# Moving the context's key spectrum out of the correlation stage and into the front of the stage before it

### What is the reference?

```python
def _L1_attn_ref(x, Wq, bq, Wk, bk, Wv, bv, temperature):   # channel attention
    q = (x @ Wq + bq).reshape(b, h, dh, t)
    k = (x @ Wk + bk).reshape(b, h, dh, t)
    v = (x @ Wv + bv).reshape(b, h, dh, t)
    attn = jax.nn.softmax(jnp.einsum('bhdt,bhds->bhts', k, v) * temperature, axis=-1)
    return jnp.einsum('bhdt,bhts->bhds', q, attn).reshape(b, t, d)

def _L1_xattn_ref(queries, keys, values, wq, wk, wv, wo):   # correlation
    Q = (queries @ wq).reshape(Bv, Lv, H, Dh).transpose(0, 2, 3, 1)
    K = (keys @ wk).reshape(Bv, Lv, H, Dh).transpose(0, 2, 3, 1)
    V = (values @ wv).reshape(Bv, Lv, H, Dh).transpose(0, 2, 3, 1)
    corr = jnp.fft.irfft(jnp.fft.rfft(Q, axis=-1) * jnp.conj(jnp.fft.rfft(K, axis=-1)), n=Lv, axis=-1)
    top_vals, top_idx = jax.lax.top_k(corr, 5)
    w = jax.nn.softmax(top_vals, axis=-1)
    ...                                    # out = sum of V rolled by each lag, times w
    return out @ wo

x = x + _L1_attn_ref(_layernorm(x), ...)
x = x + _L1_xattn_ref(_layernorm(x), ctx_1024, ctx_1024, ...)
```

### Which lines change?

The channel stage also loads the context, the key weights and the context's Fourier matrix. After its own projections and before its head pipeline, TensorE turns the context, projects the keys and takes their spectrum, with all twelve evictions on ScalarE; TensorE waits for the last of them before the first head. `a_ctx_t` and `a_k_f` live on in SBUF across both stages. The correlation stage loads three tensors fewer and starts TensorE with x. The query projection goes to four banks and begins each group as its turned quarter is copied. Two of the four evictions of the query spectrum are now on ScalarE, and VectorE begins two products after the first half of the spectrum; GpSimd does none.

```diff
@@ channel_attention_stage, sync
+            for dst, src in ((a_ctx_in, "c_ctx"), (a_w_k, "a_wk"), (a_dft, "a_dft_ctx")):
+                sp.dma_start(dst[:], io[src]).then_inc(a_loaded, 16)
@@ channel_attention_stage, scalar, between q_t and the heads
+            for q in range(4):
+                act.wait_ge(a_turned, q + 1)
+                nc.scalar.activation(a_ctx_t[:, q * BANK:(q + 1) * BANK], banks[:, q, :], ACT.Copy).then_inc(a_ctx_ready, 1)
+            for g in range(4):
+                act.wait_ge(a_tok_done, g + 1)
...
+            for n in range(4):
+                act.wait_ge(a_f_done, n + 1)
+                nc.scalar.activation(a_k_f[:, n // 2, (n % 2) * BANK:(n % 2 + 1) * BANK], banks[:, n, :], ACT.Copy)\
+                    .then_inc(a_f_ready, 1)
@@ channel_attention_stage, tensor, before the heads
             pe.wait_ge(kv_ready, 2 * B)
             pe.wait_ge(q_ready, 4)
 
+            pe.wait_ge(a_loaded, 48)
+            turn_tiles(nc, pe, a_ctx_in, ident[:], banks, a_turned)
+            for g in range(4):
+                pe.wait_ge(a_ctx_ready, g + 1)
+                for i in range(4):
+                    t = 4 * g + i
+                    ins = nc.tensor.matmul(banks[:, 4 + g, i * D:(i + 1) * D], a_ctx_t[:, t * P:(t + 1) * P], a_w_k[:],
+                                           start=True, stop=True)
+                ins.then_inc(a_tok_done, 1)
+            pe.wait_ge(a_tok_ready, 4)
+            for n in range(4):
+                for half in range(2):
+                    ins = nc.tensor.matmul(banks[:, n, :], a_dft[:, half, n // 2, :],
+                                           a_k_tok[:, half, (n % 2) * BANK:(n % 2 + 1) * BANK],
+                                           start=(half == 0), stop=(half == 1))
+                ins.then_inc(a_f_done, 1)
+            pe.wait_ge(a_f_ready, 4)
@@ correlation_stage, loads
-        LOADS = [(ident, "ident"), (w_k, "a_wk"), (w_v, "a_wv"), (w_q, "a_wq"), (dft_x, "a_dft_x"),
-                 (dft_ctx, "a_dft_ctx"), (inverse, "a_inverse"),
+        LOADS = [(ident, "ident"), (w_q, "a_wq"), (dft_x, "a_dft_x"), (w_v, "a_wv"), (inverse, "a_inverse"),
                  (w_o, "a_wo"), (lag_iota, "a_iota"), (roll, "a_roll"), (head_cols, "a_heads")]
-            sp.dma_start(ctx_in[:], io["c_ctx"]).then_inc(ctx_loaded, 16)
@@ correlation_stage, gpsimd
-            nc.gpsimd.tensor_tensor(cross[:], q_f[:, 0, :], k_f[:, 1, :], ALU.mult).then_inc(cross_ready, 1)
@@ correlation_stage, scalar (the twelve context evictions go)
+            for n in (2, 3):
+                act.wait_ge(f_done, n + 1)
+                nc.scalar.activation(q_f[:, 1, (n % 2) * BANK:(n % 2 + 1) * BANK], banks[:, n, :], ACT.Copy)\
+                    .then_inc(f_ready[1], 1)
@@ correlation_stage, vector
-            for n in range(4):
-                dve.wait_ge(f_done[1], n + 1)
...
-            dve.wait_ge(f_ready[0], 4)
-            dve.wait_ge(f_ready[1], 4)
+            for n in range(2):
+                dve.wait_ge(f_done, n + 1)
+                nc.vector.tensor_copy(q_f[:, 0, n * BANK:(n + 1) * BANK], banks[:, n, :]).then_inc(f_ready[0], 1)
+            dve.wait_ge(f_ready[0], 2)
+            nc.vector.tensor_tensor(prod[:, 0, :], q_f[:, 0, :], k_f[:, 0, :], ALU.mult).then_inc(prod_ready, 1)
+            nc.vector.tensor_tensor(cross[:], q_f[:, 0, :], k_f[:, 1, :], ALU.mult).then_inc(cross_ready, 1)
+            dve.wait_ge(f_ready[1], 2)
             chain.link(nc.vector.tensor_tensor(prod[:, 2, :], q_f[:, 1, :], k_f[:, 0, :], ALU.mult))
-            for part in range(2):
-                nc.vector.tensor_tensor(prod[:, part, :], q_f[:, part, :], k_f[:, part, :], ALU.mult)\
-                    .then_inc(prod_ready, 1)
+            nc.vector.tensor_tensor(prod[:, 1, :], q_f[:, 1, :], k_f[:, 1, :], ALU.mult).then_inc(prod_ready, 1)
             dve.wait_ge(cross_ready, 1)
             nc.vector.tensor_tensor(prod[:, 2, :], prod[:, 2, :], cross[:], ALU.subtract).then_inc(prod_ready, 1)
@@ correlation_stage, tensor (the context's turn, tokens() and frequencies() go)
             turn_tiles(nc, pe, xn, ident[:], banks, x_turned, norm.xn_ready)
-            pe.wait_ge(xt_ready, 4)
-            tokens(1, xn_t, w_q, 0)
-            frequencies(1, q_tok, dft_x, 0)
+            for g in range(4):
+                pe.wait_ge(xt_ready, g + 1)
+                for t in range(4 * g, 4 * g + 4):
+                    ins = nc.tensor.matmul(banks[:, 4 + g, t % 4 * D:(t % 4 + 1) * D], xn_t[:, t * P:(t + 1) * P], w_q[:],
+                                           start=True, stop=True)
+                ins.then_inc(tok_done, 1)
+            pe.wait_ge(tok_ready, 4)
...
```

More of the change, by code:

```diff
@@ L1707, in _, with channel_attention_stage @@
                 slot_down_y(i)
-def channel_attention_stage(nc, io, x_res):
+def channel_attention_stage(nc, io, x_res, context):
     H, DH = 16, 8
@@ L1739, in channel_attention_stage @@
         nmax, z_sum, z_inv = (sb(n, [P, DEEP, 2]) for n in ("nmax", "z_sum", "z_inv"))
+        a_ctx_t, a_k_f = context
+        a_ctx_in, a_k_tok = sb("a_ctx_in", [P, TILES, D]), sb("a_k_tok", [P, 2, B * D])
+        a_w_k, a_dft = sb("a_w_k", [P, D]), sb("a_dft", [P, 2, 2, P])
         banks = ctx.enter_context(nc.psum_tensor("h_banks", [P, 8, BANK], F32))
@@ L1756, in channel_attention_stage @@
         pool_step, split_done = sem("pool_step"), sem("split_done")
+        a_loaded, a_turned, a_ctx_ready, a_tok_done, a_tok_ready, a_f_done, a_f_ready = (sem(n) for n in (
+            "a_loaded", "a_turned", "a_ctx_ready", "a_tok_done", "a_tok_ready", "a_f_done", "a_f_ready"))
         stored = [sem(f"stored{b}") for b in range(B)]
@@ L1833, in _ @@
                                      ACT.Identity, bias=b_q[:]).then_inc(q_ready, 1)
+            for q in range(4):
[3 more added lines that the diff above has]
+                act.wait_ge(a_tok_done, g + 1)
+                nc.scalar.activation(a_k_tok[:].rearrange("p h (b d) -> p b h d", d=D)[:, 2 * g:2 * g + 2, :, :],
+                                     banks[:, 4 + g, :].rearrange("p (b h d) -> p b h d", b=2, h=2), ACT.Copy)\
+                    .then_inc(a_tok_ready, 1)
+            for n in range(4):
+                act.wait_ge(a_f_done, n + 1)
+                nc.scalar.activation(a_k_f[:, n // 2, (n % 2) * BANK:(n % 2 + 1) * BANK], banks[:, n, :], ACT.Copy)\
+                    .then_inc(a_f_ready, 1)
             for n in range(HEADS):
@@ L1935, in _, with correlation_stage @@
                 read_out(n)
-def correlation_stage(nc, io, x_res):
+def correlation_stage(nc, io, x_res, context):
     H, DH = 16, 8
@@ L1955, in correlation_stage @@
         ident = sb("ident", [P, P])
-        w_q, w_k, w_v, w_o = (sb(n, [P, D]) for n in ("w_q", "w_k", "w_v", "w_o"))
+        w_q, w_v, w_o = (sb(n, [P, D]) for n in ("w_q", "w_v", "w_o"))
         dft_x = sb("dft_x", [P, 2, 2, P])
-        dft_ctx = sb("dft_ctx", [P, 2, 2, P])
         inverse = sb("inverse", [P, 3, LAGS])
@@ L1964, in correlation_stage @@
         norm = Norm(sb, sem, sb("squares", [P, TILES, D]))
-        ctx_in = sb("ctx_in", [P, TILES, D])
-        xn_t, ctx_t = sb("xn_t", [P, TOK]), sb("ctx_t", [P, TOK])
+        ctx_t, k_f = context
+        xn_t = sb("xn_t", [P, TOK])
         v_tok = sb("v_tok", [P, TILES, D])
         v_out = sb("v_out", [P, TILES, D])
-        q_tok, k_tok = sb("q_tok", [P, 2, C]), sb("k_tok", [P, 2, C])
-        q_f, k_f = sb("q_f", [P, 2, C]), sb("k_f", [P, 2, C])
+        q_tok, q_f = sb("q_tok", [P, 2, C]), sb("q_f", [P, 2, C])
         prod = sb("prod", [P, 3, C])
@@ L1983, in correlation_stage @@
         banks = ctx.enter_context(nc.psum_tensor("a_banks", [P, 8, BANK], F32))
[L1985 to L1988, removed]
+        loaded, cross_ready, dve_step = (sem(n) for n in ("loaded", "cross_ready", "dve_step"))
+        x_turned, xt_ready, tok_done, tok_ready = (sem(n) for n in ("x_turned", "xt_ready", "tok_done", "tok_ready"))
+        f_done, f_ready = sem("f_done"), [sem("f_ready0"), sem("f_ready1")]
         v_done, v_ready, vo_done, vo_ready = (sem(n) for n in ("v_done", "v_ready", "vo_done", "vo_ready"))
@@ L2008, in _ @@
             norm_rsqrt(nc, pool, norm)
-            pool.wait_ge(f_ready[0], 4)
-            pool.wait_ge(f_ready[1], 4)
-            nc.gpsimd.tensor_tensor(cross[:], q_f[:, 0, :], k_f[:, 1, :], ALU.mult).then_inc(cross_ready, 1)
         @block.scalar
@@ L2016, in _ @@
             norm_squares(nc, act, norm, x_res[:])
[L2017 to L2024, removed]
-            for n in range(4):
-                act.wait_ge(f_done[0], n + 1)
-                nc.scalar.activation(k_f[:, n // 2, (n % 2) * BANK:(n % 2 + 1) * BANK], banks[:, 4 + n % 2, :], ACT.Copy)\
-                    .then_inc(f_ready[0], 1)
+            for n in (2, 3):
+                act.wait_ge(f_done, n + 1)
+                nc.scalar.activation(q_f[:, 1, (n % 2) * BANK:(n % 2 + 1) * BANK], banks[:, n, :], ACT.Copy)\
```

(48 more changed lines are left out.)

### What did one profiled run look like?

The page is one execution under the profiler, slowest core; times in us unless marked ns, Lnnn a source line. Parts: engine busy times, 40 slices in busy tenths (PEclk is TensorE's granted clock), DMA queues, the critical chain, the costliest instruction groups (busy, mean ns, idle before and its releaser), DMA issues. The chain is left out here.

```text
span 1866.7 us, 33871 instructions
## 1 busy us (share of the span) xinstructions
PE 1641.9 (88%) x9006; PEld 1201.1 (64%) x9008; DVE 1324.5 (71%) x2250; ACT 1295.7 (69%) x4094; POOL 1088.2 (58%) x1227
## 2 busy tenths in 40 slices
PE   5599999999999999699999999999779948997824
PEld 2456656666665666468888888878459946886612
DVE  6889989998999999636666666672523345775477
ACT  4689989998999999447777777772312236996223
POOL 1189978997998899406555556572254534332024
PEclk9589999999999999899999999999789977998956
DMA  1133323332333233310000000010235532332000
GB/s 43 40 94 104 105 91 98 105 107 82 104 107 101 90 106 104 119 49 4 9 9 9 9 5 3 6 40 1 98 116 167 192 111 74 97 91 62 1 19 23
DMA packets 75773, 130.47 MB, mean 70 GB/s; under 512 B 11027, under 2 KB 33691, under 8 KB 75275
## 3 DMA queue, kind: packets, MB, share of 16 engines
q1 hardware_dynamic: 70056, 106.81, 19.3%
q0 software_dynamic: 5600, 22.30, 3.5%
HBM read 117.69 MB, written 14.29 MB: 71 GB/s over the span
## 5 line engine op out<-in xcount | busy, mean ns | idle before, releaser
L292 POOL TENSOR_TENSOR m_work<-m_du,m_b_rows 128x1024 f32<-128x1024 f32 x256 | 600.2, 2364 | 137.8 <-DVE m_work L516 72.4
L516 DVE TENSOR_TENSOR_SCAN m_work<-m_banks,m_work 128x1024 f32<-128x1024 f32 x256 | 578.9, 2284 | 19.3 <-ACT m_banks L378 8.3
L378 ACT ACTIVATE m_banks<-m_delta,m_a_neg 128x510 f32<-128x510 f32 x512 | 361.8, 801 | 1.2 <-DVE m_work L516 1.2
L620 PEld LDWEIGHTS m_banks<-m_ident,m_work 128*128 128x128 f32 x2048 | 225.2, 143 | 145.4 <-DVE m_work L516 98.2
L620 PE MATMUL m_banks<-m_ident,m_work 128*128 128x128 f32 x2048 | 279.1, 280 | 22.9 <-DVE m_work L516 17.0
L971 ACT ACTIVATE c_e_b<-c_banks,c_nmax 128x77 f32<-128x77 f32 (+2 forms) x768 | 242.9, 341 | 72.8 <-DVE c_nmax L1074 71.9
L629 PE MATMUL m_banks<-m_hc,m_ident 128*128 128x512 f32 x512 | 263.5, 596 | 0.4
L883 POOL TENSOR_TENSOR c_e_b<-c_e_b,c_z_inv 128x154 f32<-128x154 f32 (+2 forms) x384 | 169.6, 471 | 160.5 <-DVE c_z_inv L1083 158.6
L394 ACT ACTIVATE m_hc<-m_banks,m_c_cols 128x256 f32<-128x256 f32 x512 | 242.5, 587 | 0.0
L389 ACT ACTIVATE m_hc<-m_banks,m_c_cols 128x256 f32<-128x256 f32 x388 | 194.5, 575 | 26.0 <-PE m_banks L620 26.0
L631 PE MATMUL m_banks<-m_hc,m_ident 128*128 128x512 f32 (+1 forms) x512 | 209.6, 491 | 0.0
(11 more groups left out here) (397 smaller groups left out, 2793.2 us busy)
## 6 DMA issues: line engine op xcount, KB each, us to landing
m_b_rows<-m_b_scratch SPq DMA_DIRECT2D x256, 256.0 KB, 3.2
h_v_stack<-h_piece_scratch SPq DMA_DIRECT2D x48, 96.0 KB
h_k_stack<-h_piece_scratch SPq DMA_DIRECT2D x144, 32.0 KB
c_weights<-in_c_weights SPq DMA_DIRECT2D x1, 3072.0 KB, 11.6
h_piece_scratch<-h_pieces SPq DMA_DIRECT2D x8, 384.0 KB, 3.0
e_x_sorted<-in_e_fill SPq DMA_DIRECT2D x1, 2838.0 KB
e_rows<-e_x_sorted SPq DMA_DIRECT2D x22, 129.0 KB, 3.2
e_y_back<-e_y_pairs SPq DMA_DIRECT2D x8, 256.0 KB, 4.9
```

Source lines behind the costliest of these rows:

```text
L292: nc.gpsimd.tensor_tensor(bx[slot % 2].rearrange("p (k n) -> p k n", k=CT), du[:, :, cols], over_k(b_rows[:, slot, :]), ALU.mult).then_inc ...
L378: ins = nc.scalar.activation(time(decay[slot % 2])[:, 2 * k:2 * k + 2, 1:], time(delta[:, k, cols])[:, :, 1:], ACT.Exp, scale=a_neg[:, k, ...
L516: nc.vector.tensor_tensor_scan(state[slot], decay[slot], bx[slot], 0.0, ALU.mult, ALU.add)\
L620: ins = nc.tensor.transpose(turned_block(i)[:, k * P:(k + 1) * P], state[slot % 2][:, k * QUARTER + i * P:k * QUARTER + (i + 1) * P], iden ...
```

### What were the times without the change?

| what | us |
|---|---|
| device time, median of three | 1869.16 |
| the profiled execution | 1868.52, span 1866.7 |
| TensorE busy / VectorE busy / ScalarE busy / GpSimd busy | 1641.9 / 1324.5 / 1295.7 / 1088.2 |
| channel stage: last kv projection (28 matmuls from 1552.01) | 6.21 long |
| last two `h_kv` writes of VectorE, 0.42 from 1558.25 and 0.48 from 1558.59 | end 1559.07 |
| read-out of head 0 (4 matmuls, from 1565.64); of head 4 (from 1572.56) | 2.08; 1.03 |
| correlation stage: first instruction; last addition to `x_res` starts | 1707.51; 1790.14 |
| issue of the stage's last load, `a_head_cols` | 1712.66 |
| last four tiles of `a_xn` (VectorE), from 1716.28 | 1.12 |
| two products on VectorE, from 1749.95; `cross` on GpSimd from 1748.73 | 4.40; 3.40 |

### What was expected?

Bounds: one serial chain in the correlation stage, the head pipeline in the channel stage. Correlation 21.3 us less; channel 12.0 more, 2.6 won back, net 9.4 more; together 11.9 less: 1857.3 us, range 1853.5 to 1861.5.

### Did it help?

The edit saved 0.81% of the run time.

The changed kernel takes 1854.16 us (median of four runs, 1853.56 to 1858.67) against 1869.82 us for the kernel before in runs beside it: a ratio of 0.9919, with a 95% interval of 0.9900 to 0.9938. Its profiled execution took 1854.45 us, span 1852.7.

A forecast was written before the change was run, and what follows sets the result against it.

The forecast's parts named there:

- The context out of the correlation stage: Correlation stage: without context work and three loads, x turns earlier and the query spectrum starts 16.7 us earlier.
- The products: Correlation stage, query spectrum start to inverse transform: 11.7 us instead of 14.8, so 3.1 us less.
- a slow first batch of the inverse transform: Correlation stage: the 4.05 us hole before the inverse transform closes, so its first batch is not slow, saving 1.5 us.
- The inserted block: Channel stage before the heads: 14.9 us of context work, first head at 1574.0 instead of 1562.0, 12.0 us more.
- the 3.8 us wait for the stacks: Channel stage, before the first head: the only wait the inserted work fills, 3.8 us.
- The forecast's way to a slower kernel: Channel stage: clock at half through block and into heads, 13.0 us of matmuls double, 1873 us; slower by over 0.2%: 0.02.
- The step that failed: Channel stage, heads 0 to 3: TensorE has not idled, so read-outs should not be slow, winning 2.6 us.

The follow-up runs named there:

- the repeat: The changed kernel run a second time, unaltered, against the kernel before: 1856.35 us, ratio 0.9942.
- the filled kernel: Changed kernel plus two extra 128x512 matmuls, result unread, after head 5's scores and before the first read-out: 1851.06 us, then 1854.18 us on a second run.

### Why was the prediction right, and where it was not?

**The sign, and most of the size.** The prediction was 1857.3 us with 1853.5 to 1861.5, 11.9 us less than before; 1854.16 us was measured. The main cause of the outcome is as forecast: the context's turn, key projection and spectrum, which stood in series ahead of x in the correlation stage, moved to a place where part of their time was idle anyway, and the products were hurried. The correlation stage went from 84.45 to 62.22 us and the channel stage from 173.30 to 183.46 us, 12.1 us less in sum. With the context work moved and the old products kept, the kernel took 6.5 us less than before; with the new products alone, 4.1 us less. Without the context work at all the channel stage was 172.92 us, so the block costs some 10.5 us there, not its full 14.

**The context out of the correlation stage: the size right, two steps in it not.** Forecast was a query spectrum 16.7 us sooner in its stage; it is 16.4 us (33.2 to 16.8 us). With three loads fewer the turn of x began 2.9 us sooner in the stage than the context's turn had (9.37 to 6.45 us), where 1.5 us was forecast. Half of that surplus was lost again, since the last quarter of the turn waited 0.48 us for VectorE's normalisation and the turn ran beyond the forecast 3.65 us. The query projection then took 5.22 us and not 3.99, at the half level of the clock (1.2 GHz) for most of it. These misses nearly cancel. Of the 16.4 us, 1.3 are the wait between turn and query projection, which is gone because the projection now follows quarter by quarter.

**The products: right.** Forecast were 3.1 us, plus 1.5 us from a slow first batch of the inverse transform that would run at the full clock. It was 3.3 and 1.4 us. With the new products alone in the old kernel the same two terms came out as 3.4 and 1.4 us, and the program was 4.1 us faster (ratio 0.9980, 0.9971 to 0.9990). With the products alone put back the two terms were lost again (3.3 and 1.7 us). VectorE's pair of products took 4.40 us beside GpSimd's product and 1.22 us each without it. The Trainium skill, page SBUF — State Buffer, section SBUF: two separate sides, says that a VectorE instruction with two SBUF inputs and a GpSimd instruction that reads SBUF take a shared port pair in turn, each for its whole length; the trace agrees: GpSimd's product began at 1748.73 and took 3.40 us, and VectorE's pair, begun at 1749.95, needed 1.9 us more than 2 x 1.23, as one of the two took 3.27 us. The 3.3 us is not this alone, as two products now run behind the first half of the spectrum; no run separates the two.

**The inserted block: right in kind, too dear by 2.3 us.** Forecast was a first head 12.0 us later; it came 9.7 us later in the stage (27.8 to 37.5). 0.8 us of that is the block itself, 14.05 us instead of 14.9: the two waits for the last eviction were 0.69 us each and not 0.9, and the projection took 3.74 us and not 3.99. The other 1.4 us is no merit of the change: the clock rose sooner behind the normalisation of the channel stage in that run. In the repeat of the same kernel the first head came at 39.0 us. The prediction says that the 3.8 us wait for the stacks is filled; its sum fills 2.9 us of it, and so does the trace, as the block waits 0.91 us for the last keys and values. The forecast's way to a slower kernel, the clock at half for the whole block, did not come: the granted clock is 1.00 in every window of the block.

**The step that failed.** The prediction said: "In return TensorE has not idled, so heads 0 to 3 should not be read out slowly as before", and counted 2.6 us for it. Heads 0 to 2 were read out slowly all the same (2.07, 1.91, 1.91 us), and the time from first head to stage end was 146.0 us, 0.5 more than the 145.5 of before, and 144.5 us in the repeat. With the channel stage of the kernel before it was 144.7 us in another trace, so nothing was won beyond what traces of one code differ by. What was overlooked is that the head pipeline makes a hole of its own: between the scores of the first six heads and the first read-out TensorE idles 1.94 us, shortly after a wait of 0.69 us, and the granted clock falls from 1.00 to 0.50 right there. With two spare matmuls in that hole the clock did not fall, in two traces out of two, and first head to stage end was 142.9 us both times, 2.6 us under the kernel before. The size in the forecast was right; the wait ahead of the heads, which the change filled, was not the only one that had to be.

The sum came out right for a partly wrong reason. The heads cost 3.1 us more than forecast, the block 2.3 us less, and the correlation stage gave 0.9 us more, all of it in its last 16 matmuls (1.1 us less), a matter of when the clock rises: the same code took 5.12 to 6.45 us in eight traces. Of the 2.3 us, too, 1.4 us is the clock in that run.

**What the median says beyond that.** The medians differ by 15.7 us and the changed stages by 12.1. The repeat gave 9.9 us less, with the two stages 245.4 us long (245.7 in the first trace, 257.75 before). The part ahead, whose code is the same, ended between 1532.0 and 1537.8 us in the eight traces. The excess of the first comparison and the lack of the second are of that size; 12 us lies in both intervals (11.6 to 18.7 and 7.7 to 14.2 us). What makes the part ahead vary was not tried.

### What carries over to other kernels?

Work that depends on nothing in flight is best moved to a place where its engine waits for something else, and is worth its length less what does not fit into that wait: here 16.4 us came off one stage and some 10.5 us went onto another, since only some 3 us of waiting was filled. Before counting on a full clock for TensorE, list every hole up to the stretch that is to be fast, those of the pipeline's own start included; here filling the first one did not help while the next stayed open. Close the hole that stands just ahead of a stretch in which TensorE sets the pace: in the heads it was busy for all 100 us between 1600 and 1700 in the kernel before. What a fall of the clock costs where TensorE is not the limit was not tried.

### What did the runs show of the hardware?

The clock's rise does not come at a fixed point of the program. In the channel stage TensorE begins to turn x 5.4 us after the stage starts in all traces, yet the granted clock reached 1.00 some 8 us after that in the trace of the changed kernel and some 10.6 us after it in the traces of the kernel before and of the repeat, though TensorE does the same work up to there. The query projection of 16 tiles in the correlation stage took 3.84 us in one run, where the clock had risen before it, and 5.22 us in another, where it rose within it. The Trainium skill, page TensorE: Matmul & The Clock Gate, part 1, says that the number of slow matmuls of one kernel varies from run to run with the gate's phase at its start; these traces agree, with the rise inside the program. It also means that stage lengths of single traces carry an error of one to two microseconds.

Short waits close to each other preceded the fall of the clock: from the end of the last spectrum matmul at 1569.0 to the first read-out at 1573.13 TensorE idled 0.69 and 1.94 us and was busy 1.49 us between them in the changed kernel, and the granted clock of 1572 to 1574 was 0.65, of 1574 to 1576 0.50. In the filled kernel the same stretch held 1.9 us more work and the clock stayed at 1.00.
